# First attention and feed-forward block: the words of a turn in another order

## The chip, the cores and the metric

One NeuronCore of one Trainium2 chip runs the whole network in one launch. The metric is device time in microseconds (us). The kernel has four compute engines that run side by side, each with its own queue in program order: PE (TensorE, matrix products), DVE (VectorE), ACT (ScalarE) and POOL (GpSimd). SP issues DMAs. They meet only at semaphores.

## The reference

The network has four blocks with a layer norm after each: attention, a feed-forward net, a second attention (top-k with mixed heads) and a mixture of experts. The input is `x` of 8 batches x 512 rows x 128. Only the first two blocks lie in the part that changes:

```python
qkv = x @ w_qkv.T                       # 16 heads of 8
q, k = rope(q), rope(k)
attn = softmax(where(causal, q @ k.T / sqrt(8), -inf))
x = layernorm(x + (attn @ v) @ w_out.T)
h = silu(x @ w1.T * s1) * (x @ w2.T * s2)          # 128 -> 512
h = gelu(h @ h1.T * s3); h = gelu(h @ h2.T * s4)   # 512 -> 512, twice
x = layernorm(x + h @ w3.T * s5)                   # 512 -> 128
```

## The kernel before

Three phases follow each other with a barrier between; the first (`first_phase`, line 179 on) does both blocks above for all 8 batches, and the change is in it alone. It is a software pipeline over batches. A turn `b` is cut into 8 pieces n = 0 to 7, and each piece is a string of words in `TURN` (line 170). `plan` (line 231) turns the words of all turns into one list, `PLAN`. Every engine walks that same list and does its own share of each word, so the list is the order of PE's queue, and of DVE's, ACT's and POOL's too. No planner moves anything at run time.

The words, with what each engine does for them:

- `start:0`, `start:1`: q, then k, of the next batch. PE projects twice (line 446), DVE rotates with two multiplications and an addition (L634, L635, L637), POOL splits the result into three bfloat16 parts by five operations (`split`, L395 to L399), SP writes the parts out (L337) and reads them back by twelve DMAs (L316) into `q_stack` or `k_stack`.
- `R`: scores in rows, needed only for each row's maximum. PE multiplies into two banks (L473, mask L477), DVE reduces each bank (L651). There are eleven R for each half of the heads: in pieces 0 to 3 those of this batch's second half, in 4 to 7 those of the next batch's first half.
- `mT:1`, `mT:0`: the maxima of a half are transposed by PE (L485) and split by DVE in six operations (L660 to L666). SP sends them through memory (L344, L349) into `q_stack`; the first C of that half waits for them.
- `C`: scores in columns for one pair of heads; PE writes two banks (L462), ACT takes exponentials (L590). Piece n has four C for one chunk of keys. Behind the fourth, POOL masks the chunk's diagonal (`masked`, L406).
- `V`: the product of weights and values of the chunk before (L496); it waits for that chunk's mask.
- `v`, `S0`, `S1`, `den`, `y0`, `x1`, `x1T`: values, sums, softmax denominators (PE L504, DVE reciprocal L677 and product L681), output projection, first layer norm (POOL's root L413, DVE L701) and its transpose (L520).
- `f:k`, `h1:k`, `h2:k`, `y1`, `x2`: the feed-forward net of earlier batches, `f` (L528, L529; ACT Silu L597; DVE product L707), `h1` (L537, Gelu L602), `h2` (L547, Gelu L607), `y1` (L557) and the second layer norm (L725). `h1:k` and `h2:k` are four products over 512 columns. A letter a or b means the first or the second half of them.

Two rings of PSUM banks tie the engines together. The C ring has four banks (C, v, x1T, the first product of f, h1, h2), emptied by ACT. The O ring has three (R, start, mT, den, y0, y1, the second product of f), emptied by DVE. A word may start on PE when the bank it gets, three (or four) places back in the ring, has been emptied. R and C take two banks each and wait for both ahead of their first product:

```python
def o_bank(key):
    if O.nth(key) > 3:
        pe.wait_ge(o_free, O.nth(key) - 3)
```

On POOL the order is that of the list as well: `split` at each `start`, `masked` at the last C of a piece, the root at `y0` and `y1`.

Of the kernel before, what the change touches and what calls it, by code (L numbers as in the profile page):

```python
# [164 lines left out]
def rows(bank):  # L165
# [1 line left out]

TURN = ("R v V h2:2a h2:2b S1 C R start:0 C R R C C R den:1",  # L170
# [7 lines left out]

def first_phase(nc, psum, d, x2_d, parts_d, maxes_d, arena, wts2, x2_0):

    ctx, sb, sem, sems = scope(nc)
    with ctx:
# [49 lines left out]
        def plan(b, n):  # L232
# [4 lines left out]
            out, rows_at, a = [], [], 0  # L237
            for word in TURN[n].split():
                name, _, arg = word.partition(":")
# [3 lines left out]
                elif name == "R":  # L243
                    at = sum(turn.split().count("R") for turn in TURN[n // TT * TT:n]) + out.count(("R",))
                    out.append(("R",))
# [1773 lines left out]
```

## Time and profile before

| | |
|---|---|
| time, median of 3 runs | 3034.32 us (3026.36 to 3034.89) |
| the profiled execution | 3030.27 us, span 3028.2 us |
| first phase | from 0 to 797.5 us of the span |
| turns 2 to 6 (217.73 to 658.90 us) | 86.6 to 91.3 us each |

A profile of one execution tells when each instruction ran. A row of a timeline gives the start, the duration, the engine and line, the operation, what it writes and reads, how many instructions are merged, and in brackets the idle time before it and what ended it. Turn numbers in this text are those of `b`; turn 3 runs from 306.05 to 392.68 us.

### The profile page before, as it was taken

To read this page: it belongs to the slowest core of one execution; us is meant where nothing else is said; L and a number is where in the kernel's file an instruction comes from. 1 tells how busy PE (TensorE), PEld (TensorE's weight loads), DVE (VectorE), ACT (ScalarE), POOL (GpSimd) and SP (SyncE) were. 2 spreads that over 40 slices of the span, in tenths; PEclk is the share of its full clock that TensorE was granted. 3 is DMA by queue.
4 is the path that set the end of the run, shared out by engine and by line. 5 is a ranking of instruction groups with operands and counts; after the bars stand their busy time and mean duration, and the time that the engine had idled before them with its cause. 6 is when DMAs were issued, how large, how long until landed. Compare 5 with 4: busy or idle time off the path is not lost. (4 is left out here: it accounts for less than half of the span.)

```text
span 3028.2 us, 58900 instructions
## 1 busy us (share of the span) xinstructions
PE 2561.9 (85%) x18372; PEld 1570.0 (52%) x18372; DVE 2319.0 (77%) x7745; ACT 2025.6 (67%) x5415; POOL 1305.6 (43%) x3717
## 2 busy tenths in 40 slices
PE   4799999999887888888888888888888888776998
PEld 1233444334345655565565565565555565565565
DVE  4656666664349979979989898898998998994664
ACT  1366655565368878878878878887887787773331
POOL 2212222211025656656656655665655665673000
PEclk6799999999989999999999999999999999986999
DMA  2111111001021121121212112112112112111532
GB/s 103 43 33 40 44 44 40 30 19 52 11 53 31 39 52 36 41 46 40 43 32 50 40 24 65 37 26 61 36 33 56 32 37 57 31 40 46 119 89 60
DMA packets 111292, 137.01 MB, mean 45 GB/s; under 512 B 20448, under 2 KB 90592, under 8 KB 110464
## 3 DMA queue, kind: packets, MB, share of 16 engines
q1 hardware_dynamic: 109968, 132.00, 18.1%
q8 instruction: 151, 2.47, 0.3%
q14 instruction: 165, 1.35, 0.1%
q10 hardware_dynamic: 1008, 1.18, 0.1%
HBM read 47.56 MB, written 13.24 MB: 20 GB/s over the span
## 5 line engine op out<-in xcount | busy, mean ns | idle before, releaser
L1299 ACT ACTIVATE junk<-xs,thr 128x420 bf16<-128x420 f32 (+12 forms) x832 | 465.3, 568 | 70.6 <-POOL thr L1000 55.6
L1134 PE MATMUL pt<-wsc,attn 128*128 128x128 f32 x2560 | 359.7, 289 | 98.0 <-POOL wsc L981 62.6
L1119 PE MATMUL pm<-mixin,pre_b 128*128 128x258 f32 (+15 forms) x1088 | 361.3, 447 | 90.9 <-ACT xs L1292 80.0
L1134 PEld LDWEIGHTS pt<-wsc,attn 128*128 128x128 f32 x2560 | 322.5, 198 | 190.7 <-POOL wsc L981 131.4
L1421 DVE MAX8 best<-left 128x8 f32<-128x420 f32 (+12 forms) x832 | 368.9, 484 | 0.0
L1085 PE MATMUL pa<-kT,qT 64*128 64x258 f32 (+3 forms) x1248 | 273.3, 443 | 85.7 <-ACT arena L1261 59.0
L1261 ACT ACTIVATE arena<-pa,nrm 128x258 f32<-128x258 f32 (+3 forms) x624 | 266.6, 480 | 82.8 <-PE pa L1085 76.9
L1451 DVE SCALAR_TENSOR_TENSOR attn<-xs,bound,ex 128x420 f32<-128x420 f32 (+14 forms) x480 | 226.5, 500 | 119.5 <-issue 57.9
L1119 PEld LDWEIGHTS pm<-mixin,pre_b 128*128 128x128 f32 x1088 | 175.0, 198 | 223.7 <-issue 192.4
L1318 ACT COPY at<-pt 128x128 f32<-128x128 f32 (+3 forms) x512 | 198.2, 450 | 116.3 <-PE po L1172 96.3
L1308 ACT ACTIVATE ex<-xs,negm 128x228 f32<-128x228 f32 (+15 forms) x512 | 239.0, 518 | 0.1
L651 DVE TENSOR_REDUCE row_max<-po 128x1 f32<-128x384 f32 (+3 forms) x235 | 144.9, 637 | 120.9 <-PE po L477 119.4
L981 POOL TENSOR_SCALAR wsc<-post_b,rsum 128x128 f32<-128x128 f32 x512 | 221.2, 442 | 26.3
L406 POOL TENSOR_SCALAR_AFFINE_SELECT exps<-exps 128x1024 f32<-128x1024 f32 x64 | 70.0, 1094 | 368.4 <-ACT exps L590 367.3
L1085 PEld LDWEIGHTS pa<-kT,qT 64*128 64x128 f32 x1248 | 128.3, 191 | 167.9 <-ACT arena L1261 84.0
L974 POOL TENSOR_TENSOR rsum<-ssum,powers 128x2 f32<-128x2 f32 x256 | 186.8, 730 | 63.7 <-DVE attn L1451 46.4
L1167 PE MATMUL po<-at,vx 128*64 128x64 f32 x5120 | 213.6, 235 | 0.4 <-ACT at L1318 0.4
L1359 DVE BATCH_NORM_STATS2 moments<-xs 128x6 f32<-128x388 f32 (+12 forms) x416 | 172.4, 454 | 40.0 <-ACT xs L1292 39.0
L1167 PEld LDWEIGHTS po<-at,vx 128*64 128x64 f32 x5120 | 188.5, 146 | 23.3 <-issue 13.8
L1425 DVE MATCH_REPLACE8 left<-best,left 128x420 f32<-128x420 f32 (+12 forms) x416 | 196.3, 479 | 0.0
L1363 DVE TENSOR_REDUCE negm<-xs 128x2 f32<-128x840 f32 (+15 forms) x256 | 182.4, 713 | 13.4 <-ACT xs L1292 13.4
L1292 ACT COPY xs<-pm 128x258 f32<-128x258 f32 (+15 forms) x544 | 177.8, 377 | 22.2 <-PE pm L1121 10.7
(264 smaller groups left out, 5885.7 us busy)
## 6 DMA issues: line engine op xcount, KB each, us to landing
spread<-gates_dram SPq DMA_DIRECT2D x32, 512.0 KB, 8.2
mixin<-arena SPq DMA_DIRECT2D x32, 258.0 KB
mixin<-arena SPq DMA_DIRECT2D x32, 242.0 KB
mixin<-arena SPq DMA_DIRECT2D x32, 226.0 KB
mixin<-arena SPq DMA_DIRECT2D x32, 210.0 KB
mixin<-arena SPq DMA_DIRECT2D x32, 194.0 KB
q_stack<-parts_dram SPq DMA_DIRECT2D x96, 64.0 KB
parts_dram<-parts SPq DMA_DIRECT2D x15, 384.0 KB, 2.3
```

Source lines behind the costliest of these rows:

```text
L981: nc.gpsimd.tensor_scalar(wsc[:, m % A_SLOTS], post_b[:, :], rsum[:, p, z:z + 1], 1.0, ALU.mult, ALU.mult).then_inc(attn_done, 1)
L1085: nc.tensor.matmul(bank[:, 0:jn], qT[at:at + HD1, c, P * t:P * t + P], kT[at:at + HD1, c, j0:j0 + jn], start=True, stop=True).then_inc(ful ...
L1119: ins = nc.tensor.matmul(bank[:, 0:jn], pre_b[:, :], mixin[:, m % MIX_SLOTS, j0:j0 + jn], start=True, stop=not last)
L1134: ins = nc.tensor.matmul(bank[:, P * k:P * k + P], attn[:, m % A_SLOTS, P * k:P * k + P], wsc[:, m % A_SLOTS], start=True, stop=True)
L1167: ins = nc.tensor.matmul(bank[at:at + HD1, col:col + RB], vx[:, k, HD1 * h:HD1 * h + HD1], at2[:, k, h, :], start=k == 0, stop=k == t and ...
L1261: nc.scalar.activation(dots[:, at:at + jn], bank[:, 0:jn], ACT.Copy, scale=nrm[:, b % 2, col:col + 1]).then_inc(free_sem, 1)
L1299: ins = nc.scalar.activation(junk[:, z, 0:width(n)], xs[:, m % X_SLOTS, 0:width(n)], ACT.Sign, scale=-1.0, bias=thr[:, s % LIVE, z:z + 1], ...
L1308: nc.scalar.activation(ex[:, m % E1_SLOTS, 0:width(n)], xs[:, m % X_SLOTS, 0:width(n)], ACT.Exp, bias=negm[:, s % LIVE, z:z + 1]).then_inc ...
L1318: nc.scalar.copy(at2[:, 0:t + 1, :, every(u)], banks_t[T.bank(m)][:, 0:P * (t + 1)].rearrange("p (k h i) -> p k h i", k=t + 1, h=H1)).then ...
L1421: done[z] = chain.mark(nc.vector.max(out=best[:, z, 8 * k:8 * k + 8], in_=left[:, z, 0:wn]))
L1425: done[z] = chain.mark(nc.vector.match_replace(out=left[:, z, 0:wn], in_to_replace=best[:, z, 8 * k:8 * k + 8], in_values=left[:, z, 0:wn] ...
L1451: ins = nc.vector.scalar_tensor_tensor(out=attn[:, m % A_SLOTS, 0:wn], in0=xs[:, m % X_SLOTS, 0:wn], scalar=bounds[z], in1=ex[:, m % E1_SL ...
```

## The change

Only the table of words changes. No operation is added, removed or given another size; `h2:0` and `h2:1` are written as halves, which stand side by side, `h1:2` is in halves and `h1:3` whole. `start:1` moves from piece 1 to piece 0, several R move to other pieces, `x2` moves from piece 3 to piece 2, `mT:0` moves ahead of `h2:0` and behind V. Each V but that of piece 7 stays behind the mask of its chunk.

```diff
-TURN = ("R v V h2:2a h2:2b S1 C R start:0 C R R C C R den:1",
-        "C C h2:3 R C V R start:1 C R",
-        "C C y0 C R x1 C y1 V x1T",
-        "C R f:0 C V R C f:1 x2 mT:1 f:2 f:3 h1:0 C h1:1",
-        "R C R V C R C C S0 R den:0",
-        "C h1:2 R C V R C C R h1:3a h1:3b",
-        "C R R C V R C C R",
-        "C C C h2:0 C mT:0 h2:1 V")
+TURN = ("v R V C h2:2a S1 R h2:2b start:0 R C C start:1 R R den:1 C R",
+        "C h2:3 C V R C R C",
+        "C y0 C C R x1 C y1 R x2 x1T V",
+        "C f:0 R C V f:1 mT:1 C f:2 f:3 h1:0 h1:1 C",
+        "R R C C R C V S0 R C h1:2a h1:2b R",
+        "C V R C den:0 R C C",
+        "C h1:3 R C C R V C",
+        "R C C C R C V mT:0 h2:0a h2:0b h2:1a h2:1b")
```

## Rows read from the trace of the kernel before

**Rows 1.** The page's busy times over the whole span, all engines.
```profile
PE 2561.9 (85%) x18372; PEld 1570.0 (52%) x18372; DVE 2319.0 (77%) x7745; ACT 2025.6 (67%) x5415; POOL 1305.6 (43%) x3717
```
**Rows 2.** Windows: stretch, length, busy PE, PEld, DVE, ACT, POOL, then clock, DMA.
```profile
217.73:658.90 441.17, 408.36 (x2305) 177.22 (x2302) 285.86 (x506) 271.58 (x480) 95.03 (x100) 0.98 0.12 38
...
306.05:392.68 86.63, 80.06 (x465) 34.93 (x462) 57.18 (x102) 54.31 (x96) 19.00 (x20) 1.00 0.12 38
```
**Rows 3.** PE's waits in turn 3: total us, times, longest.
```profile
PE po L473 <- DVE row_max L651: 2.7, 4, 1.3
PE pm L462 <- ACT exps L590: 1.0, 2, 0.6
...
PE pm L520 <- DVE x L701: 0.4, 1, 0.4
```
**Rows 4.** PE's timeline, turn 3: R behind start:0, start:1, h1:0, R behind R.
```profile
316.96 0.34 PE L473 MATMUL po<-k_stack,q_stack 48*128 48x384 bf16 x2 [1.32 <-DVE row_max L651]
...
327.30 1.94 PE L446 MATMUL po<-xT,wts 128*128 128x512 f32 x4
...
352.98 1.98 PE L537 MATMUL pa<-arena,ffn 128*128 128x512 f32 x4 [0.83 <-DVE arena L707]
...
378.69 0.37 PE L473 MATMUL po<-k_stack,q_stack 48*128 48x512 bf16 x1 [0.82 <-DVE row_max L651]
```
**Rows 5.** DVE's timeline, turn 3: rotation, reduction, x2, products of f:2, f:3.
```profile
315.52 0.69 DVE L637 TENSOR_TENSOR rot<-rope_t 128x512 f32<-128x512 f32 x1
316.12 0.68 DVE L651 TENSOR_REDUCE row_max<-po 128x2 f32<-128x512 f32 x1
...
347.80 1.11 DVE L725 TENSOR_SCALAR x<-res,mv,rstd 128x128 f32<-128x128 f32 x4
...
352.19 1.39 DVE L707 SCALAR_TENSOR_TENSOR arena<-po,wts,arena 128x512 f32<-128x512 f32 x2
```
**Rows 6.** DVE's groups by form, turns 2 to 6: count, busy us, mean ns.
```profile
L651 DVE TENSOR_REDUCE row_max<-po 128x1 f32<-128x384 f32 x52 | 27.8, 553 | 19.6 <-PE po L477 19.3
```
**Rows 7.** ACT's groups by form, the same turns and columns.
```profile
L590 ACT ACTIVATE exps<-pm 128x384 f32<-128x384 f32 x41 | 18.5, 492 | 10.9 <-PE pm L462 7.8 <-PE pa L462 3.1
```
**Rows 8.** POOL's timeline, turn 3: a split's first operation, the mask behind it.
```profile
316.27 0.61 POOL L395 CAST parts<-rot 128x512 bf16<-128x512 f32 x1 [11.64 <-DVE rot L637]
...
320.79 1.10 POOL L406 TENSOR_SCALAR_AFFINE_SELECT exps<-exps 128x1024 f32<-128x1024 f32 x1
```
**Rows 9.** PE's timeline, turn 3: the V behind that mask.
```profile
325.05 1.92 PE L496 MATMUL pt<-exps,v_pad 128*32 128x512 f32 x16
```
**Rows 10.** Start-up, DVE's timeline: the rotation's addition beside a split.
```profile
16.09 1.17 DVE L637 TENSOR_TENSOR rot<-rope_t 128x512 f32<-128x512 f32 x1
```
**Rows 11.** Start-up, POOL's timeline: operations of that split.
```profile
15.56 1.16 POOL L396 TENSOR_TENSOR part_t<-rot,parts 128x512 f32<-128x512 f32 x1
16.78 0.95 POOL L397 CAST parts<-part_t 128x512 bf16<-128x512 f32 x1
```
**Rows 12.** Turn 0, PE's timeline: V of chunk 1, next batch's first R, C.
```profile
87.97 2.79 PE L496 MATMUL pt<-exps,v_pad 128*32 128x384 f32 x16 [4.15 <-POOL exps L406]
...
99.46 0.61 PE L473 MATMUL po<-k_stack,q_stack 48*128 48x128 bf16 x8 [4.05 <-DMA k_stack<-parts_dram]
...
103.35 0.60 PE L462 MATMUL pa<-q_stack,k_stack 51*128 51x512 bf16 x1 [2.31 <-DMA q_stack<-maxes_dram]
```
**Rows 13.** Turn 0, SP's timeline: write-out of q, reads of q, then of k.
```profile
73.90 0.34 SPq L337 DMA_DIRECT2D parts_dram<-parts  x1
76.24 8.36 SPq L316 DMA_DIRECT2D q_stack<-parts_dram  x12
...
89.09 8.34 SPq L316 DMA_DIRECT2D k_stack<-parts_dram  x12
```
**Rows 14.** Windows: half-clock stretches in turns 4 and 2; columns as in rows 2.
```profile
405.40:412.20 6.80, 6.48 (x11) 2.22 (x12) 5.03 (x4) 4.08 (x8) 2.89 (x4) 0.50 0.20 73
296.10:299.50 3.40, 3.40 (x5) 1.33 (x4) 0.00 (x0) 1.31 (x2) 0.00 (x0) 0.51 0.00 0
```

## The prediction

> **What bounds the kernel now.** I read the page's busy times first: PE is the busiest engine of the span [rows 1], and the part that changes is the first phase alone, so the next view is the windows by turn. Over the five steady turns 2 to 6 PE is busy 408.36 of 441.17 us, and in turn 3, which ran at full clock throughout, 80.06 of 86.63 us [rows 2]. That leaves 6.57 us idle in a turn; DVE (57.2), ACT (54.3) and POOL (19.0) have far more. PE's products are the same after the change, so a steady turn can give back 6.57 us at the very most, and 5 x 80.06 = 400.3 against the 408.36 shows another 8.1 us in these turns that are products run at half clock [rows 2, 14].
>
> The third view, PE's waits in turn 3, says who ends the idle time: DVE's row reductions 2.7 + 0.5 us (the second sum is of the other bank's name), ACT's exponentials 1.0 + 0.4 + 0.2, the feed-forward product on DVE 0.8, the first norm 0.4 [rows 3]. They are short waits at fixed words. PE's timeline names the words [rows 4], and the five turns repeat them. So the change is worth what the new neighbours of each word do to these waits.
>
> **The change part by part.** No instruction is added or removed. Halves `a` and `b` that stand side by side are the same eight instructions, so writing `h2:0`, `h2:1` as halves costs and gives nothing. ACT changes its function table as often as before (17 times a turn in either list, counted from the words), so ACT stays at 54 us. What is left are the waits. I follow the new list word by word with the durations of the rows and one rule that the waits before obey: a bank counts as empty about 0.15 us after its last reader ends.
>
> *1. h1:0, gain 0.83.* Before, DVE does `x2` (1.11) and then the six operations of `mT:1` between the products of f:1 and f:2, and `h1:0` stands still 0.83 us for the product of f:2 [rows 4, 5]. Now `x2` is done a piece earlier, where DVE only waits for POOL's root. The products of f:2 and f:3 come 1.11 us earlier, their four products on PE no later: the wait goes, with 0.4 us to spare. Late next would be ACT's Silu of f:2, now behind one more C; with two table changes I find it done some 0.5 us ahead of DVE.
>
> *2. x1T, gain 0.36.* It waits 0.4 us for the last operation of `x1` [rows 3]. An R now stands between `y1` and `x1T`, about 0.5 us of PE: the wait goes.
>
> *3. C in piece 2, gain 0.15.* ACT's wait of 0.4 at the second C becomes about 0.2 at the fourth.
>
> *4. Around the projections, loss 1.1.* Before, the second R behind `start:0` waits 1.32 [rows 4], because DVE has the rotation's two multiplications and its addition (0.69) ahead of the reductions (0.68), and `start:1` meets no wait. Now both starts stand in piece 0 with R between them. With `start:0` beginning at 0 and lasting 1.8: its addition ends at 3.2, the reduction of the R behind it at 3.9, so the second half of `start:1` waits 0.2 (to 4.0) and ends at 4.85. DVE's second reduction ends at 4.45, the first multiplication of `start:1` at 5.1, so the next R waits 0.4. The second multiplication ends at 5.8, the addition at 6.5, the R's reduction (0.553 [rows 6]) at 7.0: the R after that waits 1.35, as the same pattern did before. A last R pair in piece 1 has only a short C between its two: 0.45. Sum 2.4 against 1.77 before (1.32, 0.25 and 0.2 of small ones), a loss of 0.6.
>
> To this comes a collision. While that second addition runs, POOL is now inside the split of q (3.3 to 7.8). The trace has such a meeting in the start-up: the same addition took 1.17 instead of 0.69, beside a POOL operation that ended at 16.72 [rows 5, 10, 11]. The price is 0.48 from this row; the ends are 0 (POOL yields) and 1.16 (a whole POOL operation), and I take the row, since it is the same pair of operations. The second R's wait becomes 1.85. Loss: 0.6 + 0.5 = 1.1.
>
> The Trainium skill has a rule that speaks against the change here: its page "GPSIMD Engine Reference", section "8. Key points", says that POOL shares its SBUF interfaces with VectorE and that the two contend when a VectorE instruction has two SBUF inputs. By that rule the addition, with two such inputs, collides in every turn; the start-up row agrees, with 1.17 against 0.69. If the row were an accident of the start-up and the rule did not hold, the sum would be 2.4 us less (5 x 0.48).
>
> *5. POOL's queue, no cost in steady turns.* POOL now does both splits ahead of the mask of chunk 0. A split takes 320.79 - 316.27 = 4.5 us [rows 8], so from the first addition at 3.2: splits until 7.8 and 12.3, mask (1.10) until 13.4. V of chunk 0 comes behind den, three C, an R and `h2:3`, at 14.2. Before, the mask ended at 321.9 and V began at 325.05 [rows 8, 9]: the cover falls from 3.2 us to 0.8. In turns 0 and 1 there is no `h2:3` of 3.7 us; there V waits about 3 us.
>
> *6. Pieces 4 to 7, nothing.* R directly behind R costs 0.82 for 512 columns [rows 4]; three C in a row cost one exponential's pair, 0.49 each [rows 7]. The new list has R R once more (0.7), loses the 0.82 and the 0.49 behind `h1:3`, and gains C C C `h1:3` over the border of pieces 5 and 6 (0.9 + 0.2) and four waits of about 0.2. I count 3.1 before and 3.1 after. `mT:0` moves 1 us closer to the first C of the next turn; its chain through SP ends about 2 us ahead of that C, so nothing.
>
> Sum of a steady turn: -0.83 - 0.36 - 0.15 + 1.1 = -0.24 (6.57 becomes 6.3), with 2 us either way for the errors of twelve short waits. Five turns: -1.2.
>
> *7. Turn 0, gain 4.* The next batch's first R waits 4.05 us for k [rows 12], whose twelve reads SP issues at 0.7 us each, behind the split of k [rows 13]. With `start:1` early the split of k ends while SP still issues q's reads (until 84.6); SP then needs 2.35 + 8.35 us more, ends at 95.3 instead of 97.4, and R can start 2.1 earlier. V of chunk 1 no longer waits 4.15, V of chunk 0 waits about 3 instead. The C behind waits 2.31 on the maxima [rows 12], whose DMAs stood behind k's reads: that is about another 2. Ends: 0, if the slow clock of this turn eats it, and 6.5 (4.05 + 2.31). I take 4. Turn 1 loses at V of chunk 0 what it gains at V of chunk 1. Turn 7 has no start and gains items 1 and 2, but its C stand closer together without R: nothing. The tail is the same.
>
> Total: -1.2 - 4 = -5 us on the profiled execution's 3030.27 (its span and 2.07 around it), so 3025; that execution is 4.05 under the median of the runs, to which the same difference applies: 3034.3 - 5 = 3029.
>
> **The rivals.** *Faster, 3018.* The collision of item 4 doesn't come (-0.5 a turn) and the denser piece 0 keeps the clock up. In turn 4 the granted clock was at half for 6.8 us just between `start:0` and `h2:3` [rows 14], the stretch into which the 1.94 us of `start:1` moves [rows 4]. If all half-clock time of the five turns goes, that is 8.1 us; with 5 x 0.5 it is 10.6, and 3029 - 10.6 = 3018. For it: that row. Against it: the clock also fell at `h2:0` of turn 2 [rows 14], and the stretch ahead of it, from `h1:3` on, now holds two words more (V and `mT`) and still no feed-forward product.
>
> *Slower, 3044.* POOL's mask comes too late. Beside DVE a cast of the split took 0.95 instead of 0.61 [rows 8, 11]; with three such casts in each of two splits the mask ends 2.0 us later, at 15.4, past the 14.2 at which V is due. It decides from 0.8 us on. V would wait 1.2 a turn, and this idle PE may bring one more half-clock stretch of 3.4 us, which costs 1.7: 2.9 x 5 = 14.5 on 3029, so 3044. Against it: only one addition of DVE falls into the splits, the rest of DVE's work there reads PSUM.
>
> *No change at all* is the middle: the waits only change places.
>
> **How the numbers follow.** No change within 0.3% (9.1 us, about what a measurement of this kernel can tell from nothing) is my forecast, 0.48: 3025.2 to 3043.4. Faster 0.33: the clock, or item 4 too dear, or turn 0 at its better end. Slower 0.19: the mask, or more half clock. The range for 8 in 10 goes from 3014 (the faster rival with turn 0 at its better end) to 3044 (the slower one).
>
> **What would show it.** Right: `h1:0` and `x1T` without idle time; 1.3 to 1.9 us at the second R behind `start:1`; the addition of k's rotation over 1 us; the mask of chunk 0 right behind two splits and V behind it without a wait from turn 2 on; turn 1 starting some 3 us earlier; a steady turn at 6 to 7 us of idle PE. Wrong: idle PE ahead of V of chunk 0 in steady turns, a turn with under 5 or over 8 us idle, or a different share of half clock.

## The result, and the profile after

The changed kernel takes 3025.1 us (median of 17 runs) and the kernel before 3034.89 us (median of 17 beside them). The ratio is 0.9962 with a 95% interval of 0.9946 to 0.9979, so 11.5 us less, between 6.4 and 16.4; the two medians alone differ by 9.8. The forecast was 5 us less, 3029, in a range of 3014 to 3044. Its likeliest case, no change within 0.3%, just did not come, and the next one, faster, did.

The profiled execution took 3013.14 us with a span of 3011.05, and its first phase ends at 787.32 us instead of 797.51, 10.2 us earlier. The other 7 us by which this profile is shorter lie in phases 2 and 3, whose code did not change (2223.7 instead of 2230.7 us); a second execution of the kernel before, below, took 2223.5 us there. The 10.2 us are what the change did in this profile. All lengths and idle sums by turn that stand outside a fence are added up from PE's timeline of the profile in question, from a turn's first product to the next turn's.

| turns | before, us | after, us | difference |
|---|---|---|---|
| -1 | 45.95 | 45.58 | -0.4 |
| 0 and 1 | 161.95 | 168.40 | +6.5 |
| 2 to 6 | 441.17 | 427.57 | -13.6 |
| 7 | 82.92 | 80.22 | -2.7 |

The windows of turns 2 to 6, of turn 3 alone, and of turns 0 and 1; columns as in [rows 2]:

```profile
223.82:651.39 427.57, 399.31 (x2301) 176.53 (x2300) 280.75 (x505) 272.82 (x480) 99.07 (x100) 1.00 0.12 39
309.33:394.85 85.52, 79.87 (x462) 35.31 (x461) 56.16 (x101) 54.56 (x96) 19.81 (x20) 1.00 0.12 39
55.41:132.31 76.90, 54.73 (x311) 17.71 (x311) 41.85 (x65) 23.87 (x66) 17.40 (x18) 0.63 0.13 40
132.31:223.82 91.51, 75.58 (x415) 30.07 (x414) 56.42 (x92) 46.09 (x88) 18.36 (x19) 0.91 0.10 34
```

The same two first turns in the kernel before:

```profile
55.78:129.82 74.04, 50.70 (x311) 17.57 (x311) 43.64 (x68) 23.87 (x66) 17.00 (x18) 0.68 0.13 41
129.82:217.73 87.91, 76.25 (x417) 31.51 (x414) 55.09 (x90) 49.19 (x91) 18.00 (x19) 0.91 0.11 35
```

Read the clock column first. In turns 2 to 6 it is 1.00: no stretch at half clock is left, where before there were four of together 17.0 us (0.98 in [rows 2], two of them in [rows 14]). PE's busy time fell from 408.36 to 399.31, by 9.05, for the same products. Of these, 8.1 are the clock's (408.36 less five times the 80.06 of turn 3, which ran at full clock); the other 0.95 are five times the 0.19 by which a turn's busy time fell at full clock as well (80.06 to 79.87). The kernel in which `x2` alone moved shows where those come from: the products of `h1:0`, which their wait used to cut in two. The idle time fell from 32.8 to 28.3, by 4.55. Busy and idle time together make the 13.6. In turn 0 the clock went the other way, from 0.68 to 0.63, and PE is busy 4.0 us longer there.

PE's waits in turn 3, total, times and longest, against [rows 3]:

```profile
PE po L473 <- DVE row_max L651: 2.3, 3, 1.4
PE pm L462 <- ACT exps L590: 1.1, 2, 0.9
...
PE pt L496 <- POOL exps L406: 0.6, 1, 0.6
```

The waits for `x1` (L520) and for the feed-forward product on DVE are gone, and one for POOL's mask (L406) is new. PE's timeline gives the words: `start:0` (its first half) and `start:1`, the R that waits, V of chunk 0, a later R, `x1T`, `h1:0`, R behind R, and the C behind `den:0 R C C`. It answers to [rows 4, 9].

```profile
316.27 1.02 PE L446 MATMUL pt<-xT,wts 128*128 128x512 f32 x2
...
319.45 1.98 PE L446 MATMUL po<-xT,wts 128*128 128x512 f32 x4
...
323.51 0.32 PE L473 MATMUL po<-k_stack,q_stack 48*128 48x384 bf16 x1 [1.40 <-DVE row_max L651]
...
330.63 1.92 PE L496 MATMUL pt<-exps,v_pad 128*32 128x512 f32 x16 [0.59 <-POOL exps L406]
...
333.73 0.37 PE L473 MATMUL pt<-k_stack,q_stack 48*128 48x512 bf16 x1 [0.42 <-DVE row_max L651]
...
342.18 0.60 PE L520 MATMUL pm<-wts,x 128*128 128x128 f32 x4
...
353.97 3.61 PE L537 MATMUL pa<-arena,ffn 128*128 128x512 f32 x8
...
362.60 0.27 PE L473 MATMUL po<-k_stack,q_stack 48*128 48x256 bf16 x1 [0.66 <-DVE row_max L651]
...
376.59 0.29 PE L462 MATMUL pm<-q_stack,k_stack 51*128 51x256 bf16 x2 [0.89 <-ACT exps L590]
```

All five turns repeat these waits to 0.01 us. Together with the small ones a turn idles 5.65 us instead of 6.57.

DVE's timeline of the same turn holds the addition for k and the softmax product (against [rows 5]):

```profile
322.20 0.69 DVE L637 TENSOR_TENSOR rot<-rope_t 128x512 f32<-128x512 f32 x1
...
328.56 1.06 DVE L681 TENSOR_TENSOR arena<-arena 128x512 f32<-128x512 f32 x1
```

POOL's timeline holds the fourth operation of the split of q, the last one of the split of k, the mask of chunk 0 and the first root (against [rows 8]):

```profile
322.29 1.62 POOL L398 TENSOR_TENSOR part_t<-part_t,parts 128x512 f32<-128x512 f32 x1
...
328.47 0.61 POOL L399 CAST parts<-part_t 128x512 bf16<-128x512 f32 x1
329.15 1.42 POOL L406 TENSOR_SCALAR_AFFINE_SELECT exps<-exps 128x1024 f32<-128x1024 f32 x1
...
339.10 1.01 POOL L413 TENSOR_TENSOR rstd<-var,powers 128x4 f32<-128x4 f32 x1 [2.43 <-DVE var L690]
```

These rows show who was stretched. The addition at 322.20 kept its 0.69; it is POOL's L398, begun 0.09 later, that took 1.62 instead of 1.16. Then `den`'s product (L681) took 1.06 instead of 0.69 beside a cast that had begun before it, and the mask, begun while that product ran, took 1.42 instead of 1.10.

PE's timeline of turn 0 and the start of turn 1 (against [rows 12]): V of chunk 0, V of chunk 1, first R of batch 1, first C of batch 0's second half, then `mT:0`, which transposes the maxima of batch 1's first half, and the first C of turn 1, which needs them:

```profile
79.82 3.64 PE L496 MATMUL pt<-exps,v_pad 128*32 128x512 f32 x16 [3.97 <-POOL exps L406]
...
89.76 2.79 PE L496 MATMUL pt<-exps,v_pad 128*32 128x384 f32 x16
...
98.03 0.55 PE L473 MATMUL po<-k_stack,q_stack 48*128 48x128 bf16 x8 [2.05 <-DMA k_stack<-parts_dram]
...
103.74 0.60 PE L462 MATMUL pa<-q_stack,k_stack 51*128 51x512 bf16 x1 [1.79 <-DMA q_stack<-maxes_dram]
...
131.54 0.94 PE L485 MATMUL pt<-wts,row_max 128*8 128x128 f32 x4
...
139.61 0.61 PE L462 MATMUL pm<-q_stack,k_stack 51*128 51x512 bf16 x2 [4.80 <-DMA q_stack<-maxes_dram]
```

The last two of these in the kernel before:

```profile
127.18 0.84 PE L485 MATMUL pt<-wts,row_max 128*8 128x128 f32 x3
...
135.16 0.39 PE L462 MATMUL pm<-q_stack,k_stack 51*128 51x512 bf16 x2 [1.80 <-DMA q_stack<-maxes_dram]
```

From the end of `mT` to the C that uses its maxima it is 7.1 us in both (132.48 to 139.61, 128.02 to 135.16): DVE's split and the trip through SP and memory set it. PE has less to do in the meantime now.

### The profile page after: what moved, and what is told of

It reads as the page before. It is cut to its first block and busy times, and to the rows that moved or that the text cites. A ratio compares the mean times of both kernels' runs of the same rounds, so it can differ in the third digit from the quotient of the medians.

```text
span 3011.1 us, 58891 instructions
## 1 busy us (share of the span) xinstructions
PE 2546.5 (85%) x18372; PEld 1561.4 (52%) x18372; DVE 2312.5 (77%) x7745; ACT 2024.5 (67%) x5413; POOL 1306.3 (43%) x3717
## 3 DMA queue, kind: packets, MB, share of 16 engines
q14 instruction: 165, 1.35, 0.1%
## 5 line engine op out<-in xcount | busy, mean ns | idle before, releaser
L406 POOL TENSOR_SCALAR_AFFINE_SELECT exps<-exps 128x1024 f32<-128x1024 f32 x64 | 71.6, 1119 | 363.8 <-ACT exps L590 363.2
L973 POOL TENSOR_SCALAR ssum<-ssum 128x2 f32<-128x2 f32 x208 | 44.7, 215 | 345.0 <-DVE attn L1451 343.5
```

## The experiments

All profiles are of one execution each. The table collects what the texts below use; half clock is the length of all stretches at the lower level within turns 2 to 6, each counted as 3.4 or 6.8 us.

| kernel | idle in a steady turn | half clock, turns 2 to 6 | turns 0 and 1 | phase 1 ends | ratio to before |
|---|---|---|---|---|---|
| before | 6.57 | 17.0 | 161.95 | 797.5 | 1 |
| after | 5.65 | 0 | 168.4 | 787.3 | 0.9962 [0.9946, 0.9979] |
| pieces 0, 1 new | 8.1 to 9.4 | 17.0 | 165.1 | 813.5 | 1.0086 [1.0059, 1.0113] |
| pieces 2, 3 new | 7.7 | 30.6 | 164.0 | 810.3 | 1.0039 [1.0021, 1.0056] |
| pieces 4 to 7 new | 7.65 | 23.8 | 167.0 | 812.6 | 1.0034 [1.0016, 1.0051] |
| pieces 2 to 7 new | 6.25 | 20.4 | 164.7 | 797.5 | 0.9995 [0.9976, 1.0014] |
| only `x2` moved | 5.73 | 13.6 | 164.1 | 792.7 | 0.9972 [0.9947, 0.9997] |
| old words in turns 0, 1 | 5.66 | 3.4 | 159.2 | 782.6 | 0.9961 [0.9935, 0.9987] |
| mask between the splits | 5.28 | 0 | 165.4 | 785.7 | 0.9962 [0.9940, 0.9983] |
| both of these | 5.29 | 0 | 161.1 | 785.3 | 0.9958 [0.9938, 0.9979] |
| both, R and C spread | 4.63 | 0 | 157.0 | 777.7 | 0.9941 [0.9919, 0.9963] |

The theory at the start of the experiments was that the gain is made of the waits at single words (`h1:0`, `x1T`) and of a clock that no longer falls because piece 0 is denser; the rival was that the clock's falls are a matter of the whole order, so that no part of the change carries its share alone.

**Pieces 0 and 1 alone.**

```diff
-TURN = ("R v V h2:2a h2:2b S1 C R start:0 C R R C C R den:1",
-        "C C h2:3 R C V R start:1 C R",
+TURN = ("v R V C h2:2a S1 R h2:2b start:0 R C C start:1 R R den:1 C R",
+        "C h2:3 C V R C R C",
```

> Pieces 0 and 1 of the changed order, pieces 2 to 7 of the old one. Waits: 1.77 us of the old front give way to 1.40 + 0.59 + 0.42 = 2.41, so 7.2 us of idle PE in a steady turn (old 6.57, changed 5.65). Clock theory A (start:1 in piece 0 keeps the clock up): the half clock between start:0 and h2:3 is gone, that at h2:0 stays, 3.4 us in some turns. Rival B (the back half of the turn keeps it up): half clock as in the old kernel, 17 us over turns 2 to 6. Rival C (half clock comes and goes between executions): no rule. Start: turn 0 or 1 longer than the old 74.0 and 87.9 by V of chunk 0 waiting about 4 and 2. Time: 3 to 8 us slower than before by A and B.

Measured: 1.0086, worse than either side said, and a steady turn idles 8.1 to 9.4 us. Of the 26 us that it is slower, 16 lie in phase 1 of its profile; the rest stays open. The new piece 0 has its first C ahead of `h2:2a h2:2b`; with the old piece 7, where `mT:0` stands late, that C meets the maxima's trip and waits 1.05 to 1.7 us. The seam also costs two more function table loads in a turn on ACT, as the ACT groups of turns 2 to 6 show for this kernel (45 + 20 + 20 + 10 in five turns; the changed kernel has 40 + 15 + 15 + 15, the kernel before 85 as well). The first group:

```profile
L590 ACT ACT_TABLE_LOAD x45 | 57.7, 1283 | 15.4 <-PE pm L462 8.6 <-PE pa L462 6.2
```

The clock still fell five times in turns 2 to 6, twice 16.4 us into a turn. A denser piece 0 alone does not keep it up.

**Pieces 2 and 3 alone.**

```diff
-        "C C y0 C R x1 C y1 V x1T",
-        "C R f:0 C V R C f:1 x2 mT:1 f:2 f:3 h1:0 C h1:1",
+        "C y0 C C R x1 C y1 R x2 x1T V",
+        "C f:0 R C V f:1 mT:1 C f:2 f:3 h1:0 h1:1 C",
```

> Pieces 2 and 3 of the changed order only. Waits of h1:0 (0.83) and x1T (0.36) go and 0.38 becomes 0.29: 5.3 us of idle PE in a steady turn. Turns 0 and 1 as in the old kernel within 1 us. Clock as in the old kernel by theories A and B, anything by C. Time: 5 to 8 us faster than before (6 turns x 1.3).

Measured: 1.0039, a miss in sign. The wait of `h1:0` is gone, but `x1T` now waits 1.48, and V of chunk 3 waits 1.39 for its mask: the last C of piece 3, which the mask follows, now stands behind `h1:1` instead of ahead of it, and the old piece 4 has V early. The wait of `x1T` is read in the kernel with pieces 2 to 7 new, below, where it stays.

**Pieces 4 to 7 alone.**

```diff
-        "R C R V C R C C S0 R den:0",
-        "C h1:2 R C V R C C R h1:3a h1:3b",
-        "C R R C V R C C R",
-        "C C C h2:0 C mT:0 h2:1 V")
+        "R R C C R C V S0 R C h1:2a h1:2b R",
+        "C V R C den:0 R C C",
+        "C h1:3 R C C R V C",
+        "R C C C R C V mT:0 h2:0a h2:0b h2:1a h2:1b")
```

> Pieces 4 to 7 of the changed order only. Waits 2.53 instead of 3.04: 6.1 us of idle PE in a steady turn. Clock: by A the half clock between start:0 and h2:3 stays (3.4 to 6.8 us in some turns); by B there is none in turns 2 to 6. Start: the first C of batch 1 waits longer (about 4.8 instead of 1.8), since mT:0 now stands behind V; turn 0 ends later or turn 1 is longer by up to 3. Time: by A within 3 us of before, by B 6 to 8 us faster.

Measured: 1.0034, slower than either theory said. The waits of `h1:0` (0.83) and `x1T` (0.35) stay, as they should, and a C in piece 4 waits 1.44 for exponentials. ACT's timeline of turn 3 shows the place: in the old piece 3 `h1:1` stands behind the last C, so ACT loads the table for exponentials again when the first C of piece 4 comes, and the third C waits for the banks. That the load is the whole reason was not tested.

```profile
369.24 1.28 ACT L590 ACT_TABLE_LOAD   x1 [1.92 <-PE pm L462]
```

The clock fell in every one of the turns 2 to 6, 58 to 59 us into the turn, so the new back half alone does not keep it up either. The first C of turn 1 waits 4.91, as expected (1.80 before).

The three parts are each slower alone, and the whole is faster: their effects do not add. The new waits that are named here stand where new words meet old ones.

**All but the front: pieces 2 to 7 new.** The diff is the last two taken together.

> The old pieces 0 and 1 with the changed pieces 2 to 7. Waits: 5.65 - 0.64 = 4.8 to 5.0 us of idle PE in a steady turn, the least of all. By A the half clock between start:0 and h2:3 comes back (up to 8 us over turns 2 to 6) and the time is that of the changed kernel or worse; by B it stays away and this is 3 us faster than the changed kernel in steady turns and 4 to 6 faster in turns 0 and 1, so 16 to 20 us faster than before.

Measured: 0.9995 [0.9976, 1.0014], no change; a steady turn idles 6.25 us where 4.8 to 5.0 were expected. This kernel differs from the changed one only in pieces 0 and 1, above all by where `start:1`, the R and the C stand there. Its PE timeline in turn 3 at `x1T`:

```profile
339.87 0.65 PE L520 MATMUL pm<-wts,x 128*128 128x128 f32 x4 [1.49 <-DVE x L701]
```

POOL's timeline ahead of it (the last operation of k's split, a mask, the root), and DVE's:

```profile
335.16 0.61 POOL L399 CAST parts<-part_t 128x512 bf16<-128x512 f32 x1
335.84 1.09 POOL L406 TENSOR_SCALAR_AFFINE_SELECT exps<-exps 128x1024 f32<-128x1024 f32 x1
336.90 1.01 POOL L413 TENSOR_TENSOR rstd<-var,powers 128x4 f32<-128x4 f32 x1
```

```profile
334.89 0.23 DVE L690 TENSOR_SCALAR var<-mv 128x4 f32<-128x4 f32 x1
...
337.94 1.87 DVE L701 TENSOR_SCALAR x<-res,mv,rstd 128x128 f32<-128x128 f32 x4 [1.64 <-POOL rstd L413]
```

The variance is ready at 335.12, but POOL still splits k and then masks, so the root begins at 336.90, 1.78 us late, and `x1T` stands still 1.49 although an R is ahead of it. In the changed kernel k's split ended at 329.08, and the root begins at 339.10 as soon as the variance is there. Both kernels have the same words from `y0` to `x1T`, so it is the early `start:1`, by way of POOL's queue, that frees `x1T`; the R alone does not.

The clock differs as well: in turns 4, 5 and 6 of this kernel it falls for 6.8 us 12.3 to 12.9 us into the turn, between `start:0` and `h2:3`, as it did in turn 4 of the kernel before [rows 14].

**Only `x2` moved.**

```diff
-        "C R f:0 C V R C f:1 x2 mT:1 f:2 f:3 h1:0 C h1:1",
+        "C R x2 f:0 C V R C f:1 mT:1 f:2 f:3 h1:0 C h1:1",
```

> The old order with x2 alone moved from behind f:1 to ahead of f:0, a word that only DVE executes. Step 1 of the prediction: the 0.83 us of idle PE at h1:0 is gone in turns 2 to 7, nothing else changes by over 0.3 a turn: 5.7 to 6.0 us idle, 4 to 5 us faster than before. Rival: DVE waits for POOL's root at x2 and the wait goes to f:1 or to an R, idle 6.5.

Measured: 0.9972 [0.9947, 0.9997]. The wait of 0.84 at `h1:0` is gone, and no other wait of a steady turn changed: idle 5.73 against 6.57. PE's `h1:0` in turn 3, and the window of turns 2 to 6:

```profile
350.49 3.67 PE L537 MATMUL pa<-arena,ffn 128*128 128x512 f32 x8
```

```profile
220.69:654.50 433.81, 405.14 (x2304) 176.19 (x2302) 285.36 (x506) 271.56 (x480) 94.99 (x100) 0.98 0.12 38
```

Half clock is left in turns 4 and 6 alone, both 13 us into the turn; the falls at `h2:0`, which the kernel before had in turns 2, 4 and 5, did not come. One wait less, at one word, is worth 0.84 x 5 = 4.2 us of idle time and 3.2 us of busy time (408.36 to 405.14). Of the 3.2, about 1 is `h1:0` itself, which took 1.88 + 1.98 us around its wait and takes 3.67 in one piece; the rest is the clock.

**Old words in turns 0 and 1, new ones from turn 2 on.**

`TURN` holds the new words and `TURN_0` the old ones, which turn -1 has as well. The line that counts the R changes in the same way and is left out here.

```diff
-            for word in TURN[n].split():
+            for word in (TURN if b > 1 else TURN_0)[n].split():
```

> The old words in turns -1, 0 and 1, the changed words from turn 2 on. Theory: the changed order gains 2.7 us in each turn from 2 to 7 and loses 2.9 and 3.6 in turns 0 and 1, where the POOL queue (two splits ahead of the mask) and mT:0 behind V are not covered by feed-forward products. Then turns 0 and 1 take the old 74.0 and 87.9 and turns 2 to 6 85.5: the first phase ends at about 781 us (changed kernel 787, old 798) and the time is 14 to 18 us under before. Rival (turns 0 and 1 are long because the clock falls there in any order): turns 0 and 1 as long as in the changed kernel, first phase 787. One wait of about 1 us at the seam (first C of turn 2) is to be expected.

Measured: turns 0 and 1 take 74.27 and 84.97 us, 9.2 less together than with the new words, and phase 1 ends at 782.59. What the start loses by the new order comes back when the old one is kept there. The window of turn 1:

```profile
129.77:214.74 84.97, 73.06 (x416) 30.40 (x412) 55.07 (x90) 49.08 (x91) 17.99 (x19) 0.95 0.11 36
```

Not all of the 9.2 is the words' doing: turn 1 has the words of the kernel before, which took 87.91 us for them, at a clock of 0.91. At the seam the first C of turn 2 waits 1.65. In the time of the whole (0.9961) this cannot be told from the changed kernel: the 4.7 us by which phase 1 is shorter are 0.15%, and the interval is 0.26% to either side.

**The mask of chunk 0 between the two splits.**

```diff
-TURN = ("v R V C h2:2a S1 R h2:2b start:0 R C C start:1 R R den:1 C R",
+TURN = ("v R V C h2:2a S1 R h2:2b start:0 R C C R C start:1 R den:1 R",
```

> The changed order with the fourth C of piece 0 ahead of start:1, so that POOL masks chunk 0 between the two splits. Theory (POOL's queue makes V of chunk 0 wait): its wait of 0.59 in a steady turn and of 4.0 and 1.9 in turns 0 and 1 is gone; the R behind start:0 waits 1.3 and the last R about 0.6, so a steady turn keeps 5.4 to 5.9 us idle; turns 0 and 1 together 3 to 5 us shorter; time 3 to 5 us under the changed kernel if the clock stays up. x1T still without a wait, since POOL's root is still behind nothing. Rival (it is PE's neighbours alone): no gain, V waits for another reason.

Measured: V of chunk 0 no longer waits, as PE's timeline of turn 3 shows (V has no bracket behind it), and POOL's (the mask, right behind q's split):

```profile
327.70 1.92 PE L496 MATMUL pt<-exps,v_pad 128*32 128x512 f32 x16
```

```profile
321.49 1.43 POOL L406 TENSOR_SCALAR_AFFINE_SELECT exps<-exps 128x1024 f32<-128x1024 f32 x1
```

The wait of 1.40 behind `start:1` became three of 0.83, 0.62 and 0.20. A steady turn idles 5.28 us, 0.37 less than in the changed kernel, and is 0.25 shorter (85.27 against 85.52), since its products are busy a little longer. Turn 7, which has no `start`, takes that back: the C that moved waits 1.30 there, half clock is 10.2 instead of 6.8 us, and the turn takes 82.14 instead of 80.22. Over turns 2 to 7 this kernel is 0.9 us longer than the changed one; only its first two turns are shorter, by 3.0.

**The changed kernel once more, and the kernel before once more.**

> The changed kernel once more, to see whether its clock repeats. If half clock depends on the order: none in turns 2 to 6 again, each 85.5 us. If it comes and goes between executions: some 3.4 us stretches in these turns, 86 to 89 us each.

> The kernel before once more, unchanged. If its half-clock stretches belong to its order of words: the same falls in turns 2, 4, 5 and 6 at the same words (3.4 at h2:0 of turn 2, 6.8 behind start:0 of turn 4, and so on), and turns of 86.6 us where there is none. If they are chance: other turns, other words, and then the clock's part of the gain is a matter of the one profile.

The windows of turns 2 to 6 of the changed kernel, second execution:

```profile
223.64:651.18 427.54, 399.30 (x2302) 176.54 (x2301) 280.73 (x505) 272.77 (x480) 98.98 (x100) 1.00 0.12 39
```

And of the kernel before, second execution, with the fall in turn 4:

```profile
217.58:658.65 441.07, 408.31 (x2304) 177.22 (x2300) 285.65 (x506) 271.57 (x480) 94.84 (x100) 0.98 0.12 38
405.20:412.00 6.80, 6.48 (x11) 2.23 (x12) 5.04 (x4) 4.09 (x8) 2.90 (x4) 0.50 0.20 73
```

Both repeat to 0.1 us. The falls of the clock in turns 2 to 6 (in turns 2, 4 and 5 of the kernel before, none in turn 6) belong to the order of the words, in either kernel, and their 8.1 us are part of what the change brings. The second execution of the kernel before took 3022.88 us, 7.4 less than the first, with a first phase that ends at 797.34 instead of 797.51: 7.2 of that difference lie in phases 2 and 3. A single execution's total says little about a change of 10 us here; the end of phase 1 says it to a few tenths, as far as the clock in turns 0 and 1 repeats.

**Both of the two findings together.** Old words in turns 0 and 1, the mask between the splits from turn 2 on.

> Old words in turns 0 and 1, and from turn 2 the new words with the mask of chunk 0 between the two splits. If the two findings add: turns 0 and 1 take about 74.3 and 85 us, turns 2 to 6 about 85.3 each with some 5.3 us of idle PE and no half clock, phase 1 ends near 781, and the kernel is 14 to 16 us faster than before (ratio 0.995). If the gain of the late start and that of the mask share one cause (the half clock of turn 2), phase 1 ends at 783 to 786 like either alone.

Measured: 0.9958 [0.9938, 0.9979]. Turns 3 to 6 are as expected, but turns 0 and 1 take 161.1 us, turn 2 with its wait at the seam 87.4, turn 7 again 82.0, and phase 1 ends at 785.3, 4 us later than expected. That is the end that the other case named, but not for its reason: turn 2 has no half clock here. The window of turn 0:

```profile
56.12:132.56 76.44, 55.14 (x311) 18.27 (x312) 43.63 (x68) 23.87 (x66) 16.98 (x18) 0.66 0.12 40
```

**The same with R and C spread in pieces 4 and 5.** The diff is against the kernel above.

```diff
-        "R R C C R C V S0 R C h1:2a h1:2b R",
-        "C V R C den:0 R C C",
+        "R C R C R C V S0 R C h1:2a h1:2b R",
+        "C V R C den:0 C R C",
```

> The kernel above, but no R directly behind R at the head of piece 4 (R C R C R C for R R C C R C), and den:0 C R C for den:0 R C C in piece 5. If idle PE is only a matter of neighbours, the waits of 0.66 (R behind R) and 0.89 (C behind C ahead of h1:3) shrink and a steady turn idles 4.3 to 4.8 us: about 3 to 4 us less in phase 1 than the kernel above. The rival, that the clock answers to every order of the words anew: a half-clock stretch comes back in some turn and eats 1.7 to 3.4 us a time, so nothing or less than nothing is gained.

Measured: 3017.68 us, 0.9941 [0.9919, 0.9963], the lowest median of all; the interval overlaps those of the other faster kernels. A steady turn idles 4.63 us: the wait of 0.66 became 0.32 + 0.32 (with 0.16 before in the second place), and that of 0.89 became 0.40. No half clock came back in turns 2 to 6. The windows of turn 0 and of turns 2 to 6:

```profile
56.20:129.21 73.01, 51.32 (x311) 17.63 (x310) 43.62 (x68) 23.87 (x66) 16.96 (x18) 0.71 0.13 42
213.18:638.27 425.09, 399.85 (x2305) 176.77 (x2301) 280.30 (x506) 271.67 (x479) 98.10 (x100) 1.00 0.12 39
```

Turns 0 and 1 have the same words here as in the kernel above it, and still take 4.2 us less: PE is busy 5.5 us less at another clock (0.71 against 0.66 in turn 0) and idle 1.4 us more. So in turn 0, with its long waits, the clock is not given by that turn's words alone, and of the 7.6 us between the two ends of phase 1 the spread words account for 0.66 x 5 = 3.3. Whether the rest is chance stays open: the two executions of the kernel before, with these words too, both took 74.04 us for turn 0. Against the changed kernel, phase 1 ends 9.6 us earlier, and the first two turns give more than all of it (11.4); turns 2 to 7 together are only 0.7 shorter, since turn 7 takes 82.0.

## Why the prediction was right, and where it was wrong

The time came out inside the range and on the faster side, at 11.5 us where 5 were forecast. The sum was near because two large errors of opposite sign stood in it, and that is luck: the clock in the steady turns brought 8.1 us that the forecast left to a rival, and the first two turns lost 6.5 us where it had them gain 4. The idle time of the steady turns brought 4.6 us where 1.2 were said.

Of the signs that it gave for being right, two came: no wait at `h1:0` and `x1T` in the steady turns, and 1.40 at the second R. The others did not: the addition kept its 0.69, V waits in the steady turns, turn 1 starts 2.5 us later instead of 3 earlier, and a steady turn idles under 6 us. Of its signs for being wrong, idle PE ahead of V and another share of half clock came.

*Step 1, `h1:0`: right in cause and size.* Moving `x2` alone took the wait from 0.84 to nothing and touched no other wait of a steady turn.

*Step 2, `x1T`: right in outcome, wrong in reason.* The step said that the R ahead of it covers the 0.36. But the R is no addition: it takes the place of a V, which stood between `y1` and `x1T` and took longer. PE's timeline of turn 3 in the kernel before has it:

```profile
337.44 1.50 PE L496 MATMUL pt<-exps,v_pad 128*32 128x384 f32 x16
```

So the change takes some 1 us of cover away from `x1T`, and with the R in place and `start:1` late it waited 1.49. It is POOL's root that decides, and the step looked at DVE and PE alone. Step 5 went through POOL's queue for the mask, but not for the root behind it. In turn 1, where there is no `y1` yet, `x1T` waits 1.72 in the changed kernel.

*Step 3, C of piece 2: about right.* 0.29 at the fourth C, where 0.2 was said.

*Step 4, around the projections: the size failed, at the collision.* The step predicted 0.2 inside `start:1`, 0.4 at the next R, 1.85 at the one behind it and 0.45 at the last. PE shows none, none, 1.40 and 0.42, in sum 1.82 instead of 2.9, so the loss of 1.1 is 0.05. The R's wait is what the step gave without the collision (1.35). The collision did come, but POOL paid for it. The step took the start-up row, where the addition took 1.17 [rows 10], as the price of any meeting of these two operations. What that row shows is a meeting in which POOL's operation began first (15.56 against 16.09, [rows 10, 11]). In turn 3 the addition begins first (322.20 against 322.29) and POOL's operation is the one that is stretched, 1.62 for 1.16. Turn 1 of the changed kernel has the other case again; DVE's timeline there, and POOL's:

```profile
149.04 1.41 DVE L637 TENSOR_TENSOR rot<-rope_t 128x512 f32<-128x512 f32 x1
```

```profile
148.75 1.15 POOL L398 TENSOR_TENSOR part_t<-part_t,parts 128x512 f32<-128x512 f32 x1
149.97 0.95 POOL L399 CAST parts<-part_t 128x512 bf16<-128x512 f32 x1
```

Here the addition begins 0.29 after POOL's operation and takes 0.72 more, and the cast that begins during the addition takes 0.34 more. In each such meeting in the first phase, of this addition or `den`'s product with an operation of POOL, the one that began later took longer, by the time that they overlap less some 0.14 us (0.86 gave 0.72, 0.60 gave 0.46, 0.47 gave 0.33), and the other one was not delayed by it.

So the engines do not meet only at semaphores. The Trainium skill states the rule, without the price, on its page "SBUF — State Buffer", section "SBUF: two separate sides": the ports that VectorE and GpSimd share are an exclusive lock; between a VectorE instruction with two SBUF inputs and a GpSimd one that reads SBUF, the one that starts first holds it for its whole instruction, and the other is blocked. The traces agree, with the numbers above. The sentence that the prediction weighed, of the page "GPSIMD Engine Reference", tells only that the two contend, and not which of them waits.

*Step 5, POOL's queue: failed by 0.59 a turn.* The step had the mask end 0.8 us ahead of V. Counted from `start:0` at 316.27, the splits begin at 3.40 instead of 3.2, L398 takes 0.46 more and the mask 0.32 more, both from collisions, and V is due 0.4 earlier since the R ahead of it wait less: 0.8 becomes -0.6. The prediction held that all of DVE's other work beside the splits reads PSUM; `den`'s product (L681) reads SBUF, and it is what stretches the mask. The slower rival named this place and the right kind of cause, with too high a price (1.2) and with more half clock behind it, which did not come. Steps 4 and 5 together come to 0.05 + 0.59 = 0.64 where 1.1 was said.

*Step 6, pieces 4 to 7: 0.6 too dear.* The waits of these pieces add up to 2.53 (0.66, 0.16, 0.89, 0.21, 0.24, 0.21, 0.16), where 3.1 were counted. So a steady turn idles 5.65 us, where 6.3 were forecast.

*Step 7, turns 0 and 1: wrong in sign.* The first R of batch 1 begins 1.4 us earlier and waits 2.05 instead of 4.05; 2.1 was said. The C behind it was to gain as much again, and gained nothing (103.74 against 103.35). The step had the DMAs of the maxima stand behind k's reads. The last operation of DVE's split of the maxima and the write-out on SP, before and then after, show what they stood behind:

```profile
99.23 0.42 DVE L666 CAST max_parts<-neg_left 8x512 bf16<-8x512 f32 x1
99.68 0.30 SPq L344 DMA_DIRECT2D maxes_dram<-max_parts  x1
```

```profile
99.64 0.42 DVE L666 CAST max_parts<-neg_left 8x512 bf16<-8x512 f32 x1
100.08 0.30 SPq L344 DMA_DIRECT2D maxes_dram<-max_parts  x1
```

SP was through with k's reads at 97.43 and 96.16, and the write-out began when DVE's split ended, 0.4 us later now than before. So k's earlier reads could not help this C. V of chunk 0 waits 3.97 where 3 was said, and V of chunk 1 not at all, as said. What the step missed is at the border to turn 1. It took the nearer `mT:0` for harmless because the trip of the maxima ends 2 us ahead of the first C. That holds in the steady turns, where `h2:0` and `h2:1` stand between (the same new order of piece 7 makes them do that). In turn 0 there is no feed-forward product yet; V, which used to follow `mT:0`, now precedes it, and the first C waits 4.80 instead of 1.80. The kernel with only pieces 4 to 7 new shows the same (4.91), and with old words in turns 0 and 1 it waits 1.89. V of chunk 0 in turn 1 waits 1.87, which the step set against V of chunk 1. And the clock of turn 0 fell from 0.68 to 0.63, 4.0 us of busy time. In all, turn 0 idles 1.2 us less and turn 1 idles 4.3 more. Old words in these two turns gave 9.2 us back, which shows the place, though 2.9 of these come from a turn 1 that is shorter than the kernel before had it. Of the 4.0, the two kernels with equal words in turn 0 (76.44 and 73.01 us) show that up to 3.4 can come without other words there.

*The faster rival came true in the steady turns.* It said that all half-clock time of the five turns goes, 8.1 us, and it went; the second execution repeats it. Its reason, the denser piece 0, is not shown. Without the new pieces 0 and 1 the clock falls at just that place in three turns of five; with them and old words elsewhere it falls too, and moving `x2` alone removed the falls at `h2:0` but not those. All kernels with the new order from turn 2 on kept full clock in turns 3 to 6, and all others lost some. Which waits decide is not settled. The sum of a turn's idle time alone does not: with only `x2` moved, all five turns idle 5.72 to 5.75 us and two of them have a fall, and turn 2 of the last two kernels idles 7.2 and 6.6 us without one.

In turn 7 the forecast was nothing, and 2.7 us went: idle time fell from 8.18 to 6.8 and half clock from 10.2 to 6.8 us.

## What to carry to other kernels

Where two engines take turns at a resource, look in the trace at which of the two began first before a stretched operation is used as a price: in turn 3 a start 0.09 us earlier made POOL pay instead of DVE. When a word is moved, follow every queue in which it has an entry past all later customers of that engine, here POOL's root as well as its mask, and look at what a word that moves away used to cover, here V ahead of `x1T`. Check the first and the last turns of a pipeline separately, since words that hide a trip in the steady state are missing there. Parts of an order that was made as a whole can't be tested as if they added: each of the three parts alone was slower. Single neighbours could be mended one at a time, for about the waits that were read for them (0.84 us a turn at `h1:0`, 0.66 by the spread R and C). Most of the 9.6 us by which the last kernel's phase 1 beats the changed one's is not from there, though, but from its first two turns.

## What the runs showed of the hardware that was not expected

The clock of PE follows the order of the words to 0.1 us from one execution to another in the steady turns, in the kernel before and in the changed one, and a single wait of 0.84 us taken out at one word changed in which turns it fell (one execution of that kernel). In turn 0 the same words ran at 0.66 and 0.71 in two kernels that differ only later on, each executed once; the two executions of the kernel before ran at 0.68 there.

A meeting of DVE's addition or product, both operands in SBUF, with POOL's operations delays only the later of the two, by the overlap less 0.14 us; overlaps of up to 0.15 us cost nothing.
